# One recurrent product moved from TensorE to VectorE, a warming unit dropped, the last store split, and all orders of work changed

**Profile.** How to read it: one execution, slowest core, us unless ns; L and a number is a source line. 1 busy time by engine, 2 the same in 40 slices (tenths; PEclk the granted TensorE clock), 3 DMA queues, 4 the chain that set the end, 5 groups by cost and what they waited for, 6 DMA issues and landing times.

```text
span 86.2 us, 1723 instructions; the slowest of 8 cores (84.3 to 86.2 us)
## 1 busy us (share of the span) xinstructions
PE 80.9 (94%) x524; PEld 57.3 (66%) x524; DVE 63.3 (73%) x165; ACT 47.2 (55%) x192; POOL 35.6 (41%) x66
## 2 busy tenths in 40 slices
PE   5938999999999999999999999999999999999970
PEld 5925344545652433579696999585897676999860
DVE  0241173999999999999879997999975250587990
ACT  2303068635654998776269795999879334200600
POOL 3059409996929819987401354043006000005100
PEclk9999999999999999999999999999999999999999
DMA  1889998999995299980000000000000000000003
GB/s 26 213 150 330 371 175 284 366 354 371 255 356 162 36 358 272 283 214 30 0 8 0 0 0 0 0 11 0 0 0 0 0 4 0 0 8 0 0 25 97
DMA packets 4995, 10.25 MB, mean 119 GB/s; under 512 B 1401, under 2 KB 2618, under 8 KB 4730
## 3 DMA queue, kind: packets, MB, share of 16 engines
q1 hardware_dynamic: 4840, 10.07, 38.8%
q10 hardware_dynamic: 146, 0.07, 0.4%
HBM read 9.48 MB, written 0.26 MB: 113 GB/s over the span
## 4 chain that ended last, share of the span: by engine, by line
PE 80%; DVE 7%; DMA 5%; issue 2%; POOL 1%; POOLq 1%; ACT 0%; SPq 0%; DVEq 0%
PE bank L422 23%; PE bank L520 9%; PE bank L545 7%; PE bank L569 7%; DMA xt<-x 5%; PE net L626 5%; PE net L609 5%; PE bank L443 4%; PE bank L528 4%; PE bank L506 4%; PE bank L432 2%; PE bank L561 2%; PE bank L495 2%; DVE gate_s L1026 1%; PE net L616 1%
## 5 line engine op out<-in xcount | busy, mean ns | idle before, releaser
L692 ACT ACTIVATE junk<-bank 128x128 bf16<-128x128 f32 (+1 forms) x44 | 11.5, 278 | 9.0 <-PE bank L422 5.0
L422 PE MATMUL bank<-Wq,xT 128*128 128x512 f32 x32 | 15.3, 607 | 0.0
L714 ACT ACTIVATE prob<-bank,nb 128x96 f32<-128x96 f32 x32 | 10.5, 344 | 0.8 <-DVE nb L951 0.7
L422 PEld LDWEIGHTS bank<-Wq,xT 128*128 128x128 f32 x32 | 5.7, 190 | 6.2 <-issue 6.1
L692 ACT ACTIVATION_READ_ACCUMULATOR junk<-bank 128x1 f32 (+1 forms) x44 | 9.2, 209 | 0.0
L804 POOL TENSOR_TENSOR t<-t,rq 128x512 f32<-128x512 f32 x5 | 5.2, 1040 | 7.6 <-DVE t L939 7.6
L774 POOL TENSOR_TENSOR rq<-sse,neghalf 128x4 f32<-128x4 f32 x8 | 8.1, 1008 | 0.6
L520 PE MATMUL bank<-kTb,qT 128*128 128x96 f32 x64 | 8.3, 275 | 0.0
L520 PEld LDWEIGHTS bank<-kTb,qT 128*128 128x128 f32 x64 | 7.7, 192 | 0.8 <-issue 0.8
L704 ACT ACTIVATE cT<-bank 128x512 f32<-128x512 f32 x5 | 3.0, 597 | 9.3 <-PE bank L545 9.3
L569 PE MATMUL bank<-Wo,cT 128*128 128x256 f32 x32 | 7.8, 386 | 0.0
(11 more groups left out here) (125 smaller groups left out, 175.9 us busy)
## 6 DMA issues: line engine op xcount, KB each, us to landing
Wq<-wq SPq DMA_DIRECT2D x4, 512.0 KB, 11.7
Wo<-wo SPq DMA_DIRECT2D x4, 512.0 KB, 6.0
d_s<-d1w SPq DMA_DIRECT2D x1, 1024.0 KB, 11.1
d_s<-d2w SPq DMA_DIRECT2D x1, 1024.0 KB, 13.3
Wk<-wk SPq DMA_DIRECT2D x2, 256.0 KB, 5.5
Wv<-wv SPq DMA_DIRECT2D x1, 512.0 KB, 7.2
rows_s<-rows SPq DMA_DIRECT2D x1, 512.0 KB, 15.8
Vb<-Va SPq DMA_DIRECT2D x3, 128.0 KB, 8.5
```

The source lines that it names most:

```text
L422: last = nc.tensor.matmul(dst, xT[:, n, c, :], w[:, c, :], start=(c == 0), stop=(c == DC - 1))
L692: last = nc.scalar.activation(junk[rows_, at % 2, 128 * h:128 * h + 128], bank_of(of, i)[rows_, 128 * h:128 * h + 128], ACT.Square, accum_ ...
L714: last = nc.scalar.activation(prob[:, b, at:at + BAND], bank_of("S", s)[:, 128 * c:128 * c + BAND], ACT.Exp, bias=nb[:, s, c:c + 1], accum ...
```

**Timings so far.**

| | us |
|---|---|
| median of 3 runs (lowest to highest) | 88.87 (88.53 to 89.15) |
| profiled execution, its own time | 87.93 |
| its span on the slowest core (all cores: 84.3 to 86.2) | 86.2 |
| busy in it: TensorE / VectorE / ScalarE / GpSimd | 80.9 / 63.3 / 47.2 / 35.6 |
| granted TensorE clock | full in every slice |
| last three stores issued at | 82.98, 83.51 and 84.14 |
| from issue to landing of a store, lowest to highest | 1.6 to 1.7 |

**Task.**

```python
    x_norm = layer_norm(x, in_gamma, in_beta)
    thought = x_norm[:, -1, :] @ agg_w + agg_b
    for _ in range(K_STEPS):                       # 4
        t = layer_norm(thought, pn_gamma, pn_beta)
        t = gelu(t @ d1_w + d1_b)                  # 256 -> 1024
        thought = thought + (t @ d2_w + d2_b)      # 1024 -> 256
    broadcast = (thought @ bc_w + bc_b)[:, None, :]
    gate = sigmoid(x @ gate_w + gate_b)
    out = layer_norm(x + gate * broadcast, out_gamma, out_beta)
...
    xn = _layernorm(x)
    s = attention(xn, Wq, Wk, Wv, Wo, qn_w, kn_w)  # q, k: rms norm, rotation; softmax over the window; @ Wo.T
    g = silu(ffn(xn, ...))                         # the function above
    return x + s * g
```

**Modification.** In the last network step (ON_DVE = (3,)) gelu writes 8 values for each partition in place of a copy 32 wide, VectorE multiplies the eight 128x256 blocks of d2's weights by them and adds them up (d2v0 to d2v3, two blocks each), and TensorE sums over the partitions with two products of 128x128 by one column of ones. VectorE's th is then one addition; trow and d2T of that step are gone. The unit warm:5 (two products of ones by ones) ahead of the keys is gone. The right half of tile 2's store is issued in two pieces, partitions 0 to 63 by SyncE and 64 to 127 by ScalarE, and ScalarE asks for the identity matrix before the weight rows. All lists of order, banks and buffers are different: among them, qmul of steps 2, 5 and 7 and norm of step 4 go from VectorE to GpSimd, and one more pTe copy goes from ScalarE to VectorE.

```diff
--- before.py
+++ after.py
@@ -24,6 +24,7 @@
 G = HEADS // KV
 WINDOW = 64
 HID, K_STEPS = 1024, 4
+ON_DVE = (3,)
 OWN = BATCH * T // CORES
 TILES = OWN // 128
 STEPS = TILES * KV
@@ -48,69 +49,69 @@
 
 
 PE_ORDER = units("""
-    warm:0 warm:1 warm:2 warm:3 xT:1 warm:4 xT:2 warm:5 Ka:1 Ka:2 rep:0 K:1 K:2 Q:4 mean:0 Q:0 var:0 V:2 Q:1 aggm:0
-    V:1 kT:2 mean:1 xT:0 Q:5 var:1 T:0 K:0 d1:0 Q:2 Q:7 d2:0 Q:3 T:5 d2T:0 Q:6 mean:2 T:4 kT:0 var:2 kT:1 G:1 T:1
-    S:5 S:4 d1:1 S:1 T:3 S:0 d2:1 S:3 T:7 G:2 d2T:1 T:6 S:7 mean:3 T:2 S:6 var:3 X:0 S:2 X:3 C:0 d1:2 O:0 C:3 X:2
-    d2:2 O:3 d2T:2 C:2 X:7 mean:4 X:4 X:6 var:4 X:5 O:2 d1:3 X:1 C:5 C:6 C:4 d2:3 C:1 d2T:3 O:4 bc:0 O:5 O:6 C:7 O:1
-    O:7
+    warm:0 warm:1 warm:2 warm:3 xT:1 warm:4 xT:2 Ka:1 Ka:2 rep:0 K:2 K:1 Q:0 mean:0 Q:4 var:0 V:1 Q:1 aggm:0 Q:5
+    mean:1 xT:0 V:2 var:1 kT:2 K:0 d1:0 Q:6 Q:7 d2:0 Q:3 d2T:0 Q:2 mean:2 T:5 T:1 var:2 T:0 kT:0 G:2 T:4 kT:1 d1:1
+    S:0 S:5 d2:1 G:1 d2T:1 T:7 S:1 mean:3 T:2 S:7 var:3 S:2 X:0 T:3 d1:2 C:0 S:3 S:4 X:1 d2:2 X:5 O:0 d2T:2 C:5
+    mean:4 T:6 C:1 var:4 X:2 X:3 S:6 C:2 d1:3 X:7 C:3 X:4 C:7 O:2 C:4 O:3 d2:3 X:6 O:1 bc:0 O:4 C:6 O:7 O:6 O:5
 """)
 
 ACT_ORDER = units("""
-    xTe:1 xTe:2 ksq:1 ksq:2 qsq:4 qsq:0 ve:2 qsq:1 ve:1 kTe:2 xTe:0 qsq:5 ve:0 ksq:0 gelu:0 qsq:2 qsq:7 trow:0
-    rows:0 qsq:3 qTe:5 qsq:6 qTe:4 kTe:0 kTe:1 qTe:1 gate:1 gelu:1 exp:5 trow:1 exp:0 exp:3 gate:2 qTe:2 pTe:0 exp:4
-    exp:2 gelu:2 exp:7 trow:2 exp:6 cTe:2 pTe:7 exp:1 pTe:5 gelu:3 cTe:6 cTe:4 trow:3 cTe:1 cTe:7 silu:2 silu:1
+    xTe:1 xTe:2 ksq:2 ksq:1 qsq:0 qsq:4 ve:1 qsq:1 qsq:5 xTe:0 ve:2 kTe:2 ve:0 ksq:0 gelu:0 qsq:6 qsq:7 trow:0
+    rows:0 qsq:3 qsq:2 qTe:1 qTe:0 kTe:0 qTe:4 kTe:1 gelu:1 trow:1 exp:0 gate:2 qTe:2 gate:1 exp:5 exp:1 gelu:2
+    exp:2 trow:2 exp:3 exp:4 exp:7 cTe:1 pTe:3 cTe:2 exp:6 gelu:3 cTe:7 cTe:4 pTe:6 cTe:6 silu:2 silu:1
 """)
 
 DVE_ORDER = units("""
-    stats:1 xn:1 stats:2 xn:2 wplus:0 tab:1 tab:0 cen:0 krot:2 qrot:4 fve:0 kcos:2 stats:0 ft:0 qrot:0 aggv:0 tab:2
-    kadd:2 xn:0 agg:0 qcos:0 qrot:1 qadd:0 qcos:1 cen:1 krot:1 qcos:4 fve:1 kcos:1 qTe:0 ft:1 qadd:4 qrot:5 kadd:1
-    qcos:5 zz:0 qadd:5 krot:0 qmul:5 kcos:0 qadd:1 kadd:0 qrot:2 qcos:2 qadd:2 qmul:2 qrot:7 th:0 qcos:7 cen:2
-    qadd:7 qrot:3 fve:2 qmul:7 qcos:3 ft:2 qadd:3 msk:5 gbias:1 qrot:6 zz:1 mx:5 qTe:3 qcos:6 msk:0 qadd:6 mx:0
-    msk:3 qTe:7 mx:3 th:1 rinv:0 qTe:6 gbias:2 cen:3 rinv:3 msk:4 msk:6 fve:3 mx:4 msk:2 ft:3 mx:2 cTe:0 pTe:3 zz:2
-    mx:6 rinv:2 msk:7 rinv:4 rinv:5 mx:7 norm:4 cTe:3 pTe:2 msk:1 mx:1 rinv:7 norm:7 th:2 rinv:6 norm:6 cen:4 pTe:4
-    fve:4 pTe:6 rinv:1 ft:4 zz:3 pTe:1 cTe:5 th:3 bcv:0 hb:0 gu:2 gu:1 gy:2 gy:1 gst:2 gst:1 gz:2 gz:1 gg:2 gg:1
-    so:1 fin:1 so:2 fin:2
+    stats:1 xn:1 stats:2 xn:2 wplus:0 tab:1 tab:0 cen:0 krot:2 krot:1 fve:0 kcos:1 kcos:2 ft:0 stats:0 aggv:0 kadd:1
+    xn:0 agg:0 tab:2 kadd:2 qrot:1 qrot:0 cen:1 qcos:1 qrot:5 fve:1 qadd:1 qcos:5 ft:1 qadd:5 qcos:0 qrot:4 zz:0
+    qcos:4 krot:0 qadd:4 kcos:0 qadd:0 kadd:0 th:0 cen:2 qTe:5 fve:2 qrot:2 qrot:6 qcos:2 ft:2 qadd:2 qrot:3 qrot:7
+    zz:1 qcos:7 msk:0 qadd:7 mx:0 qcos:3 gbias:2 qadd:3 th:1 gbias:1 qTe:7 cen:3 rinv:0 msk:5 msk:1 fve:3 mx:5 mx:1
+    ft:3 msk:2 pTe:0 qTe:3 zz:2 rinv:1 mx:2 cTe:0 rinv:5 msk:3 qcos:6 mx:3 pTe:1 msk:4 qadd:6 pTe:5 mx:4 rinv:2
+    msk:7 th:2 rinv:3 mx:7 cTe:5 cen:4 rinv:4 qTe:6 fve:4 rinv:7 pTe:2 norm:7 ft:4 msk:6 mx:6 zz:3 pTe:7 rinv:6
+    norm:6 cTe:3 pTe:4 d2v0:3 d2v1:3 d2v2:3 d2v3:3 th:3 bcv:0 hb:0 gu:2 gu:1 gy:2 gy:1 gst:2 gst:1 gz:2 gz:1 gg:2
+    gg:1 so:1 fin:1 so:2 fin:2
 """)
 
 POOL_ORDER = units("""
-    lrs:1 lrs:2 zero:0 kr:1 kr:2 rq:4 root:0 rq:0 lrs:0 kmul:2 rq:1 qmul:0 root:1 rq:5 qmul:4 kmul:1 kr:0 qmul:1 rq:2 rq:7
-    kmul:0 rq:3 rq:6 root:2 qmul:3 qmul:6 norm:0 norm:3 root:3 norm:2 norm:5 root:4 norm:1 grs:2 grs:1
+    lrs:1 lrs:2 zero:0 kr:2 kr:1 rq:0 root:0 rq:4 lrs:0 kmul:1 rq:1 kmul:2 rq:5 root:1 qmul:1 qmul:5 kr:0 qmul:4 qmul:0
+    kmul:0 rq:7 rq:6 rq:3 rq:2 root:2 qmul:2 qmul:7 qmul:3 norm:0 root:3 norm:1 norm:5 qmul:6 norm:2 norm:3 norm:4
+    root:4 grs:2 grs:1
 """)
 
 ... 
 ...
-K_SLOTS = [[2, 1], [0]]
-T_SLOTS = [[4, 3], [0, 5, 7], [1, 6], [2]]
-PROB_SLOTS = [[5], [0, 4], [3, 2, 6], [7, 1]]
-PT_SLOTS = [[0, 3, 2, 7], [4], [6], [5, 1]]
-CT_SLOTS = [[0, 3, 2, 5], [6, 7], [4], [1]]
+K_SLOTS = [[2, 0], [1]]
+T_SLOTS = [[1, 2], [0, 6], [5, 7], [4, 3]]
+PROB_SLOTS = [[0, 1, 4], [5, 3, 6], [2], [7]]
+PT_SLOTS = [[0, 1, 2, 7], [5, 3, 4, 6]]
+CT_SLOTS = [[0, 5], [1], [2, 7], [3, 4, 6]]
 
 
 def slot(table, i):
@@ -190,6 +191,7 @@
         sums = sb("sums", [128, D])
         zz = sb("zz", [128, K_STEPS, HC])
         hT = sb("hT", [128, HC, STRIP])
+        hs = sb("hs", [128, K_STEPS, HC])
         dsum = sb("dsum", [128, K_STEPS, DC])
         hb = sb("hb", [128, D])
 
@@ -249,8 +251,8 @@
         ac = {u: sem("act_" + u) for u in dict(ACT_ORDER)}
         dv = {u: sem("dve_" + u) for u in dict(DVE_ORDER)}
         po = {u: sem("pool_" + u) for u in dict(POOL_ORDER)}
-        dve_link, pool_link, dve_sq, dve_sc = (
-            sem(n) for n in ("dve_link", "pool_link", "dve_sq", "dve_sc"))
+        dve_link, dve_part, pool_link, dve_sq, dve_sc = (
+            sem(n) for n in ("dve_link", "dve_part", "pool_link", "dve_sq", "dve_sc"))
 
         def after_pe(eng, kind, i):
             eng.wait_ge(pe[kind], place(PE_ORDER, kind, i))
@@ -408,12 +410,12 @@
                         sp.wait_ge(dve_left, 1)
                         sp.dma_start(out[1, :, 0:D // 2], res[:, 1, 0:D // 2]).then_inc(st_out[1], 16)
                         after_dve(sp, "fin", 2)
-                        sp.dma_start(out[1, :, D // 2:D], res[:, 1, D // 2:D]).then_inc(st_out[1], 16)
+                        sp.dma_start(out[1, 0:64, D // 2:D], res[0:64, 1, D // 2:D]).then_inc(st_out[1], 16)
                     else:
                         after_wide(sp, "fin", i)
                         sp.dma_start(out[i - 1], res[:, i - 1]).then_inc(st_out[i - 1], 16)
             for n in (1, 2):
-                sp.wait_ge(st_out[n - 1], 16 * n)
+                sp.wait_ge(st_out[n - 1], (16, 48)[n - 1])
 
         @block.tensor
         def _(eng):
@@ -616,6 +618,13 @@
                     last = nc.tensor.transpose(net_turned[:, 128 * c:128 * c + 128], row[:, 128 * c:128 * c + 128],
                                                identf[:, :])
                 last.then_inc(pe[kind], 1)
+
+            def net_sums(k):
+                after_dve(eng, "d2v3", k)
+                for m in range(DC):
+                    last = nc.tensor.matmul(net_agg_out[:, m:m + 1], sums[:, 128 * m:128 * m + 128], ones[:, 0:1], start=True,
+                                            stop=True)
+                last.then_inc(pe["d2"], 1)
 
             def net_d2(k):
 
@@ -673,7 +682,10 @@
                 if kind == "d1":
                     net_d1(i)
                 if kind == "d2":
-                    net_d2(i)
+                    if i in ON_DVE:
+                        net_sums(i)
+                    else:
+                        net_d2(i)
                 if kind == "d2T":
                     net_turn("d2T", i, trow, "trow")
                 if kind == "bc":
@@ -731,13 +743,16 @@
 
             def gelu(k):
                 after_dve(eng, "zz", k)
+                if k in ON_DVE:
+                    nc.scalar.activation(hs[:, k], zz[:, k], ACT.Gelu).then_inc(ac["gelu"], 1)
+                    return
                 if k > 0:
                     after_pe(eng, "d2", k - 1)
                 nc.scalar.activation(hT[:, :, :], zz[:, k].unsqueeze(2).to_broadcast([128, HC, STRIP]),
                                      ACT.Gelu).then_inc(ac["gelu"], 1)
 
+            eng.dma_start(identf[:, :], ident).then_inc(l_ident, 16)
             eng.dma_start(wrows_in[:, :], wrows.rearrange("(o a) d -> o (a d)", o=1)).then_inc(l_wrows, 16)
-            eng.dma_start(identf[:, :], ident).then_inc(l_ident, 16)
             for kind, i in ACT_ORDER:
                 if kind == "rows":
                     halve_rows()
@@ -757,6 +772,8 @@
                     net_row_out("trow", i, "d2", trow)
                 if kind == "gelu":
                     gelu(i)
+            after_dve(eng, "fin", 2)
+            eng.dma_start(out[1, 64:128, D // 2:D], res[64:128, 1, D // 2:D]).then_inc(st_out[1], 16)
 
         @block.gpsimd
         def _(eng):
@@ -851,7 +868,7 @@
 
         @block.vector
         def _(eng):
-            chain = [0]
+            chain, parts = [0], [0]
 
             def link(ins):
 
@@ -999,7 +1016,35 @@
                 eng.wait_ge(l_agg, 16)
                 two_rows(agg_s, f0).then_inc(dv["aggv"], 1)
 
+            def hidden_sums(k, part):
+
+                if part == 0:
+                    after_act(eng, "gelu", k)
+                    eng.wait_ge(l_d2, 16)
+                    after_pe(eng, "aggm", 0)
+                    if k - 1 in ON_DVE:
+                        after_pe(eng, "d2", k - 1)
+                else:
```

(48 more changed lines are left out.)

**Effect.** Change in run time: +2.9%.

The changed kernel took 91.38 us (median; 90.50 to 93.74), the kernel before 88.94 us beside it (88.53 to 89.15). The ratio is 1.0287, with a 95% interval of 1.0222 to 1.0352: 2.9% slower, outside the range of the prediction. The profiled execution took 92.14 us. One remark for the numbers further down: on the chip of the first four experiments some or all cores of every execution, those of the kernel before too, also lost clock (about 0.81 for some us between 18 and 32 us in the profiled ones), and executions of about 100 us, in which two to four cores stood at a mean clock of 0.84, are not compared.

A forecast was written before the change was run, and what follows sets the result against it. The prediction took TensorE to bound the kernel and summed 88.87 - 0.9 (net TensorE work) + 0.3 (wait) - 0.1 (store) to a stated 88.0 us, rounded up to 88.1 for the new orders, range 87.0 to 89.2.

The forecast's parts named there:

- TensorE's work and waits ahead of the broadcast product decide: Up to the broadcast product at about 75.5 us, TensorE's work and waits set the time; net work 0.9 us less.
- The second product moved to VectorE: Last network step: 1.00 and 0.22 us off TensorE, column sums add 0.6, waiting for VectorE's sums perhaps 0.3.
- The unused unit as a saving of 0.3 us: Ahead of the keys: removing the 0.45 us unit saves only 0.3, since the key weights may land while it runs.
- the other orders stay neutral: VectorE loses three query scalings and one normalisation where 93% busy, which should keep the other reorderings neutral.
- The split store as a saving of 0.1 us: At the end: splitting a store that takes 1.6 us to land saves perhaps 0.1 us.
- The strongest way to a slower time: Last step: exp of step 6, a table load and four VectorE units delay the sums; TensorE waits 1.5-2 us; about 89.8.

The follow-up runs named there:

- the first four experiments: Changed kernel with warm:5 back, 91.0 us; kernel before without warm:5, 91.5, or with split store, 90.37; changed kernel with warm:5 and TensorE product back, 91.72; kernel before 89.65.

**Why the prediction was wrong.**

The prediction was 88.1 us, in a range of 87.0 to 89.2, and the kernel took 91.38 us against 88.94 us. The main cause is in two parts of about the same size, neither of which was in the sum. First, the filler products ahead of the keys are gone, and on some cores the clock of TensorE then falls to half while the key products run. That is about 1.3 us of the time: 2.44 us in all less the 1.13 us that a core at full clock lost. It varies from 0.4 us in the shortest of the four executions to 3.7 us in the longest. Second, the new lists of order and buffers cost 1.4 us ahead of the broadcast product: they keep VectorE idle, and TensorE is short of work after that. The split store adds 0.45 us, and the moved product, the one real gain, gives 0.75 us back. On cores at full clock, from the first key product to the end of the span, the terms are +1.4 - 0.75 + 0.45 and 0.05 for the rest of the tail, so 1.15, and 1.13 was measured (79.47 us after, 78.34 before); with the clock's 1.3 us they come to 2.4, as the times do, though the clock's share is what was left over and so must close the sum.

- **That TensorE's work and waits ahead of the broadcast product decide: right for the stretch up to it.** Of the 1.13 us, 0.62 were lost there. The other 0.51 were lost behind it, nearly all by the split store.
- **The second product moved to VectorE: right, and undervalued.** Forecast were 1.22 us taken from TensorE, 0.6 added, and a wait of 0.3, a gain of 0.3. The column sums took 0.47 us and the wait was 0.25, which makes 0.5. With this product put back on TensorE the kernel was 0.7 us slower (91.72 us against 91.0 us), and the stretch up to the broadcast product 0.73 us longer. The 0.2 us between the two are not accounted for.
- **The unused unit as a saving of 0.3 us: the step that failed first.** The unit is two products of ones by ones, a filler ahead of the key products. The prediction asked only when the key weights land, and took the filler as dead work. On the cores where these weights landed late, TensorE then stood idle; on seven of the 24 cores profiled without the filler, after waits of 1.15 to 1.92 us, the granted clock was at half for 3 to 7 us while the key and query products ran. With the filler, in five profiled executions of five kernels, it happened on none of 40 cores. A core with one such fall was 1.4 to 1.7 us longer (80.9 to 81.2 us from the first key product, where 79.5 is normal), the one with the longest 3.4 us (82.9 us). As the slowest of eight cores sets the time, one such core is enough, and in all eight executions of the changed kernel at least one core has a mean clock of 0.981 or less. In twelve executions with the filler, on the chip where the changed kernel ran again, two have such a core. With the filler alone taken out of the kernel before it took 91.5 us where that took 89.65 us (one of four executions, of 89.75 us, was no longer); with the filler alone put into the changed kernel, the loss shrank from 2.9% to 1.5% (91.0 us against 89.65 us, on another chip). Nor was there anything to save: the first key product began at 5.9 to 7.6 us on the cores of the changed kernel and at 5.9 to 7.9 us on those of the kernel before. The Trainium skill, in "TensorE: Matmul & The Clock Gate", Part 1, says that "the default state is throttled, and activity releases the throttle". The rows agree, since the clock was full again only after some us of dense products.
- **That the other orders stay neutral: failed.** The prediction read that VectorE was relieved of four operations in a stretch where it was 93% busy, between 50 and 60 us, and took that as room. Only one of the four, a normalisation at 58.13 us, lies in that stretch; the three query scalings stood at 30.45, 35.01 and 39.30 us. And VectorE became busier there, 9.90 us of ten where it had been 9.29. With the new lists alone, and all else as before, the stretch from the first key product to the broadcast product grew from 67.05 to 68.42 us. VectorE's list has the sum and the layer norm of a network step ahead of the next query tiles, and TensorE's list has the transposes and the mean that feed them behind two query projections, the first of which waits for VectorE's last operation on the history keys. VectorE stood still for 2.5 and 1.5 us between 31 and 37 us, where it had been busy for 4.9 of the 5 us between 31 and 36. Of the 1.4 us, 0.74 show as time in which TensorE was not busy (27.26 of 28 us between 20 and 48 us, against 28.00). How the rest is spread is open. That the idle time of VectorE causes it is read from the waits; no run moved those two units alone. Nor was the loss allowed for in the number: the terms of the sum, 88.87 - 0.9 + 0.3 - 0.1, come to 88.2 and not to 88.0, so that a forecast of 88.1 left nothing for the new orders.
- **The split store as a saving of 0.1 us: the wrong sign.** Alone in the kernel before it made the end 0.4 us later: 514 and 553 ns to issue where one store took 332, and 2.0 us to landing where it was 1.6. The Trainium skill, in "DMA: Bandwidth & Descriptors", section "Issuing engines are not separate DMA queues", says that issuing from several engines only saves the sequencer's time. Against the one whole store not even that was saved here, as each of the two issues side by side took longer.
- **The strongest way to a slower time, sums that come 1.5 to 2 us late, did not happen.** They came 0.25 us late. The forecast of this part held: the sums began 3.2 us after the first product of the step ended (forecast about 3.5), and TensorE had about 7 us of other work until they were done.

Open is what decides which core's clock falls. In the changed kernel one core waited 1.52 us and kept its clock, and another fell after 1.47 us. Two more cores without the filler ran their first key products at half speed (about 1.2 us for one, 0.59 us is normal) though the record grants them the full clock; one had waited 0.76 us ahead of the transposes of x, the other 0.57 us ahead of the keys. Of the 40 cores with the filler one had a slow key product too (1.06 us), after it had stood for 1.55 us ahead of the transposes. The order of ScalarE's two loads was not tried alone; the fall happened with both.

**What to carry to other kernels.**

A filler product ahead of a wait for a transfer need not be dead work: before it is taken out, look on every core at how long TensorE would stand until the weights land, and at the granted clock in the us after it. A count of what an engine is relieved of tells nothing about its waits; look up where in the trace each of these operations stood, and read, for each strict list, which unit stands in front of a producer on the other engine. And a median over cores hides what one core of eight does to the time.

**What the runs showed of the hardware that was not expected.**

- After a wait of 1.84 us for the key weights the clock of one core stood at half until past 15 us, though TensorE was busy all the time from 7.5 us on (0.58 of full between 8 and 10 us, 0.50 between 10 and 15 us). With a filler of 0.45 us, and waits of up to 1.36 us for the key weights behind it, no fall ahead of 15 us is recorded on any of 40 profiled cores; but two executions with the filler that were not profiled have a core at a mean clock of 0.981.
- The record of the clock and the products can differ: at a recorded 1.00 a key product took 1.19 us.
- Two stores of 32 KB issued at one moment by SyncE and ScalarE were slower than one of 64 KB from SyncE: up to 2.1 us to landing against 1.6, and 507 and 548 ns to issue against 332. No run shows whether the second issuing engine or the halved size does it.
